# The low part of the value weights: from GpSimd to VectorE, behind the centring, with the query rows normalised in between

## The chip, the cores and the metric
The kernel runs on the 8 cores of one Trainium2 chip. Each core has a TensorE (PE in the profile), a VectorE (DVE), a ScalarE (ACT), a GpSimd (POOL), and SyncE (SP), which here issues all the transfers. The metric is the device time of the slowest core in microseconds: 297.3 us as the median of three runs of the kernel before (296.98 to 297.3).

## What is computed
One layer over a sequence of 2048 tokens of width 512, in fp32. The tokens are normalised (mean and deviation, no weights); an attention with 32 heads of 16 and an expert network are computed from the normalised tokens and added to the input. Cut to what matters here:

```python
xn = (x - mean(x)) / sqrt(var(x) + 1e-5)
q, k, v = (xn @ W.T for W in (Wq, Wk, Wv))         # 32 heads of 16; q, k rotated
gate = q . mean of k over each chunk of 64 keys     # 4 best chunks per query and head, own chunk always
p = softmax(q k^T / 4 over the allowed keys)
o = p @ v; o = o * rms(o) * o_norm_weight * sigmoid(xn @ Wg1.T @ Wg2.T)
out = x + o @ Wo.T + selected_expert(xn)            # one of 8 experts of rank 64 per token
```

## The kernel before
Each core owns 256 queries (four chunks of 64) and computes keys and values of all 2048 tokens for itself, so there is no traffic between cores. The order of the keys differs by core, the core's own tokens first. The tokens stand in four blocks of 512.

Products that need more than one pass's precision are made of three: an operand is split into a high part, its rounding to fp32r, made on ScalarE, and a low part, the difference, made on VectorE or GpSimd; then high x high, low x high and high x low are summed on TensorE. `xh`/`xl` are these parts of a block of transposed tokens (two slots; `token_high`, `token_low`), `wh`/`wl` those of the weights, with slot 0 for the keys and slot 1 for the values.

The layer norm is folded into the weights: the mean of each weight column is subtracted (`weight_mean` on TensorE, then `centre` for the keys in four steps and `centre_pair` for the values in two, on VectorE), and the deviations are applied later, for the keys through the rotary tables (`fold`, after TensorE has `spread` the deviations over a bank), for the values as ScalarE's scale at the evacuation (`v_copy`). The query rows alone are normalised themselves: `statistics(0)`, `inverse_deviations(0)` and `normalise_queries` (L1319) on VectorE, then TensorE turns them (`turn_queries`, L655) and ScalarE copies them out (`query_rows`).

Every engine's order is written out by hand, and semaphores hold the engines together. The stretch that the change touches:

- TensorE: the projection of keys of block 0 (`project_first(0)`, `project_keys(1, ...)`, L682) with `weight_mean(1)` between them, `spread(0)` (L646), `turn_queries` (L655), then four value tiles (`v_tile(0)` to `v_tile(3)`, L710, 12 matmuls each), and then block 1. The first value tile waits for both low parts of the value weights (`wlv_done` 2). The second writes `ROW_BANK` and so waits for `fold(0)`. The fourth writes the first one's bank and so waits for the first `v_copy`.
- ScalarE: `deviations(0)`, the high parts of the value weights (L1129, two of 128x1024), those of the tokens of block 1 (L1085), `query_rows`, `high(0)` (it waits for the rotation's sums), `v_copy(0)` (L1106).
- VectorE: `statistics(0)`, `inverse_deviations(0)`, `normalise_queries()` (L1319), `centre_pair(0)` and `(1)` (L1297), `token_low(1, k)` four times (L1369), `fold(0)` (L1328), `rotate(0)`, `rotate(1)`, `key_sums(0)` (L1395), `statistics(1)` (L1303), `key_sums(1)`.
- GpSimd: first the low parts of the value weights (L1675), two instructions of 128x1024, then a memset of ones beside the values (L1682; the values lie over the raw weights, so it waits for all low parts), then the rotation's sums (L1690, L1691), the second and third parts of the keys (L473, L463).
- SP: the weights, the tokens of block 0, `load_x(0)`, tables, then `load_xt(1)` (L495). When the queries are turned (`tp_done`), `load_x(1)` (L490), the queries' side, `load_xt(2)`. Then the store of unit 0 (L549, it waits for `lowest(0)` on GpSimd), `load_x(2)`, a table, the store of unit 1, `load_xt(3)` (L495).

Block 3's tokens, once landed, pass through ScalarE and a last part on GpSimd to the widened weights of the low-rank product (L1700), for which `low_rank` (L723) on TensorE waits. Behind it come the query projections (L694) and `project_keys(8, ...)` (L682), the first projection unit of the last block.

Of the kernel before, what the change touches and what calls it, by code (L numbers as in the profile page):

```python
# [20 lines left out]
KT = D // P  # L21
# [152 lines left out]
def build(nc, x, xt, xq, wqkv, wlr, wg2, wo, wa, wb, onorm, br, rope, ropeq, krows, cbias, fut, perm, identf, identb, tri,  # L174
# [7 lines left out]
    with ExitStack() as ctx:  # L182
# [1107 lines left out]
        def _(dve):  # L1290
# [4 lines left out]
            def centre_pair(i):  # L1295
                dve.wait_ge(w_mean, 2)
                nc.vector.tensor_tensor(raw[:, 1, 2 * i:2 * i + 2, :], raw[:, 1, 2 * i:2 * i + 2, :],  # L1297
                                        ps[:, W_MEAN[1], :].unsqueeze(1).broadcast_to((P, 2, D)), ALU.subtract).then_inc(w_centred, 1)
# [17 lines left out]
            def normalise_queries():  # L1316
                dve.wait_ge(ln_inv, 1)
                for t in range(QT):
                    cp = nc.vector.tensor_scalar(x_sb[:, t, :], x_sb[:, t, :], mv[:, t, 0:1], rstd[:, 0, t:t + 1],  # L1319
                                                 ALU.subtract, ALU.mult)  # L1320
                cp.then_inc(xq_ready, 1)
# [39 lines left out]
            def weight_low(k):  # L1361

                dve.wait_ge(wh_done, k + 1)
                nc.vector.tensor_tensor(wl[:, 0, k, :], raw[:, 0, k, :], wh[:, 0, k, :].bitcast(F32), ALU.subtract).then_inc(wl_done, 1)

            def token_low(b, k):
                n = KT * b + k
                dve.wait_ge(xh_done, n + 1)
                nc.vector.tensor_tensor(xl[:, b % 2, k, :], xt_sb[:, k, :], xh[:, b % 2, k, :].bitcast(F32),  # L1369
                                        ALU.subtract).then_inc(x_split, 1)  # L1370
# [36 lines left out]
            dve.wait_ge(sqrt_loaded, 1)  # L1407
            statistics(0)
            inverse_deviations(0)
            normalise_queries()  # L1410
            centre_pair(0)
            centre_pair(1)
            for k in range(KT):
                token_low(1, k)
            fold(0)
# [254 lines left out]
        @block.gpsimd  # L1670
        def _(pool):

            for i in range(2):
                pool.wait_ge(wh_done, KT + i + 1)
                nc.gpsimd.tensor_tensor(wl[:, 1, 2 * i:2 * i + 2, :].rearrange("p k n -> p (k n)"),  # L1675
                                        raw[:, 1, 2 * i:2 * i + 2, :].rearrange("p k n -> p (k n)"),
                                        wh[:, 1, 2 * i:2 * i + 2, :].rearrange("p k n -> p (k n)").bitcast(F32),
                                        ALU.subtract).then_inc(wlv_done, 1)

            pool.wait_ge(wlv_done, 2)  # L1680
            pool.wait_ge(wl_done, KT)
            nc.gpsimd.memset(v4[:, :, :, HD:VW], 1.0).then_inc(ones_set, 1)  # L1682
# [183 lines left out]
```

## Time and profile before

| | |
|---|---|
| median of three runs | 297.3 us (296.98 to 297.3) |
| the profiled execution's own time | 295.69 us |
| its span on the slowest core (core 4) | 293.9 us |
| spans of the eight cores | 289.6 to 293.9 us |
| PE busy | 280.6 us, 95% |
| DVE busy | 229.5 us, 78% |
| ACT busy | 178.3 us, 61% |
| POOL busy | 103.8 us, 35% |
| first 92 us | projections, the stretch of the change at 20 to 45 us |
| behind it | gates, experts, then the loop over 32 heads |

Times in the trace count from the span's start on each core, in microseconds. A busy share is an average over the whole span; matmuls are pipelined, so a busy TensorE is not one at its peak. Where a row of a timeline has a bracket, it gives the idle time of that engine ahead of the row and what ended it.

### The profile page before, as it was taken

To read this page: it belongs to the slowest core of one execution; us is meant where nothing else is said; L and a number is where in the kernel's file an instruction comes from. 1 tells how busy PE (TensorE), PEld (TensorE's weight loads), DVE (VectorE), ACT (ScalarE), POOL (GpSimd) and SP (SyncE) were. 2 spreads that over 40 slices of the span, in tenths; PEclk is the share of its full clock that TensorE was granted. 3 is DMA by queue.
4 is the path that set the end of the run, shared out by engine and by line. 5 is a ranking of instruction groups with operands and counts; after the bars stand their busy time and mean duration, and the time that the engine had idled before them with its cause. 6 is when DMAs were issued, how large, how long until landed. Compare 5 with 4: busy or idle time off the path is not lost.

```text
span 293.9 us, 8949 instructions; the slowest of 8 cores (289.6 to 293.9 us)
## 1 busy us (share of the span) xinstructions
PE 280.6 (95%) x3636; PEld 216.8 (74%) x3636; DVE 229.5 (78%) x673; ACT 178.3 (61%) x261; POOL 103.8 (35%) x93
## 2 busy tenths in 40 slices
PE   8699699999979999999999999999999999999995
PEld 8377588888867887788357777778777787777763
DVE  0548895883599955998689999899988999888673
ACT  2422426334413427564168898989989899999740
POOL 0000768477359995436538010411022003301010
PEclk9889799999999999999999999999999999999999
DMA  6997391899840683898972434234432444331001
GB/s 129 230 279 229 104 326 47 136 240 213 269 170 0 175 212 80 153 338 185 182 256 86 109 109 109 71 99 109 112 107 69 102 109 110 95 86 43 2 2 71
DMA packets 23016, 40.82 MB, mean 139 GB/s; under 512 B 4672, under 2 KB 12672, under 8 KB 22144
## 3 DMA queue, kind: packets, MB, share of 16 engines
q1 hardware_dynamic: 22976, 40.25, 52.6%
q8 instruction: 29, 0.48, 0.7%
q14 instruction: 11, 0.09, 0.1%
HBM read 32.64 MB, written 7.60 MB: 137 GB/s over the span
## 4 chain that ended last, share of the span: by engine, by line
PE 66%; DMA 11%; DVE 9%; SPq 4%; POOL 3%; ACT 3%; issue 3%; DVEq 0%; POOLq 0%
PE ps L795 13%; PE ps L839 13%; PE ps L825 9%; DMA qstack<-xt 6%; PE ps L710 6%; PE ps L815 5%; DMA qstack<-x 4%; PE ps L682 4%; PE ps L767 3%; PE ps L935 3%; PE ps L694 2%; PE ps L925 2%; PE ps L1012 2%; DVE arena L1303 2%; POOL arena L463 1%
## 5 line engine op out<-in xcount | busy, mean ns | idle before, releaser
L1236 ACT ACTIVATE arena<-ps 128x1024 f32<-128x1024 f32 (+1 forms) x96 | 88.0, 919 | 11.5 <-PE ps L815 7.9
L795 PE MATMUL ps<-kstack,qstack 127*32 127x512 bf16 x640 | 82.4, 384 | 0.2
L1530 DVE TENSOR_REDUCE arena<-ps 128x1 f32<-128x512 f32 x96 | 62.9, 691 | 10.4 <-PE ps L795 10.3
L839 PE MATMUL ps<-arena,vall 128*17 128x256 f32 (+3 forms) x1024 | 65.0, 307 | 0.0
L839 PEld LDWEIGHTS ps<-arena,vall 128*17 128x17 f32 x1024 | 41.7, 96 | 11.0 <-ACT arena L1236 0.8
L1526 DVE CUSTOM_DVE_ANT_0 ps<-ps,tri_sb 128x512 f32<-128x512 f32 x64 | 43.9, 691 | 4.4 <-PE ps L795 4.4
L795 PEld LDWEIGHTS ps<-kstack,qstack 127*32 127x32 bf16 x640 | 25.3, 94 | 9.4 <-DVE arena L1530 2.8
L825 PE MATMUL ps<-qstack,kstack 128*128 128x128 bf16 (+3 forms) x384 | 30.8, 225 | 0.3 <-ACT arena L1236 0.3
L825 PEld LDWEIGHTS ps<-qstack,kstack 128*128 128x128 bf16 x384 | 24.5, 98 | 8.9 <-issue 8.0
L710 PE MATMUL ps<-wh,xh 128*128 128x512 f32 x64 | 26.4, 412 | 2.6 <-POOL wl L1675 2.6
L1748 POOL TENSOR_TENSOR arena<-arena 128x256 f32<-128x256 f32 x7 | 4.3, 614 | 60.4 <-ACT arena L1257 60.4
L1369 DVE TENSOR_TENSOR xl<-qstack,xh 128x512 fp32r<-128x512 f32 x16 | 15.0, 980 | 13.6 <-ACT xh L1085 13.6
L710 PE MATMUL ps<-wh,xl 128*128 128x512 f32 x64 | 25.4, 398 | 0.0
L710 PE MATMUL ps<-wl,xh 128*128 128x512 f32 x64 | 25.4, 397 | 0.0
L1114 ACT CAST arena<-arena 128x1024 bf16<-128x1024 f32 x8 | 8.3, 1043 | 27.6 <-POOL arena L1691 27.6
L815 PE MATMUL ps<-qstack,kstack 128*32 128x256 bf16 x512 | 23.6, 273 | 0.0
L682 PE MATMUL ps<-xh,wh 128*128 128x512 f32 x56 | 22.6, 404 | 0.0
L682 PE MATMUL ps<-xl,wh 128*128 128x512 f32 x56 | 21.8, 390 | 0.0
L682 PE MATMUL ps<-xh,wl 128*128 128x512 f32 x56 | 21.8, 390 | 0.0
L1209 ACT COPY qstack<-ps 32x512 bf16<-32x512 bf16 (+1 forms) x32 | 17.6, 551 | 6.6 <-PE ps L767 5.8
L463 POOL TENSOR_TENSOR arena<-arena 128x1024 bf16<-128x1024 f32 (+1 forms) x9 | 17.9, 1989 | 8.8 <-ACT arena L1119 8.3
L480 POOL TENSOR_SCALAR maskq<-arena 128x256 bf16<-128x256 f32 x7 | 7.5, 1069 | 38.1 <-DVE arena L1498 37.8
(193 smaller groups left out, 551.8 us busy)
## 6 DMA issues: line engine op xcount, KB each, us to landing
k_parts<-arena SPq DMA_DIRECT2D x16, 384.0 KB, 6.4
kstack<-k_parts SPq DMA_DIRECT2D x32, 192.0 KB, 3.2
qstack<-x SPq DMA_DIRECT2D x4, 1024.0 KB, 11.2
kstack<-k_parts SPq DMA_DIRECT2D x32, 128.0 KB, 3.1
qstack<-xt SPq DMA_DIRECT2D x3, 1024.0 KB, 10.5
arena<-rope SPq DMA_DIRECT2D x4, 512.0 KB, 12.8
kstack<-k_parts SPq DMA_DIRECT2D x32, 64.0 KB, 3.1
vall<-wqkv SPq DMA_DIRECT2D x4, 256.0 KB, 5.1
```

The costliest lines, as they stand in the source:

```text
L463: ops.tensor_tensor(parts[:, v % 4, :, 2, 0:wd], rot[:, v % 4, :, 0:wd], parts[:, v % 4, :, 1, 0:wd], ALU.subtract).then_inc(lo_done, 1)
L682: mm = pe.matmul(pbank(u, half), a[:, 0, k, m * P:(m + 1) * P], b[:, n % 2, k, :], start=(k == 0 and a is wh and b is xh), stop=(k == KT - ...
L710: mm = pe.matmul(ps[:, V_BANKS[t % len(V_BANKS)], :], a[:, n % 2, k, at:at + P], b[:, 1, k, :], start=(k == 0 and a is xh and b is wh), st ...
L795: mm = pe.matmul(o, qstack[0:P - 1, h, q0:q0 + 32], kstack[0:P - 1, h % RING, key:key + BW], start=True, stop=True, tile_position=(0, at))
L815: mm = pe.matmul(dst[32 * r:32 * r + 32, at:at + q1 - q0], kstack[:, h % RING, k0:k0 + 32], qstack[:, h, q0:q1], start=True, stop=(j > 1), ...
L825: mm = pe.matmul(dst[:, at:at + q1 - q0], kstack[:, h % RING, j * P:(j + 1) * P], qstack[:, h, q0:q1], start=True, stop=(j > 1))
L839: mm = pe.matmul(PV[32 * r:32 * r + VW, q0:q1], v4[:, h, j, :], prob[:, i % PROBS, at:at + q1 - q0], start=(j in PV_FIRST), stop=(j in PV_ ...
L1209: nc.scalar.copy(qstack[KR:P, h:heads[-1] + 1:2, :], MISCB[KR:P, 0:NQ * len(heads)].rearrange("p (h c) -> p h c", c=NQ)).then_inc(misc_rea ...
L1236: nc.scalar.activation(prob[:, i % PROBS, 0:WIDTH[g]], s2_pair(i)[:, 0:WIDTH[g]], ACT.Exp, scale=float(HD) ** -0.5).then_inc(exp_done, 1)
L1369: nc.vector.tensor_tensor(xl[:, b % 2, k, :], xt_sb[:, k, :], xh[:, b % 2, k, :].bitcast(F32), ALU.subtract).then_inc(x_split, 1)
L1526: nc.vector.tensor_tensor_reduce(out=S1[i % 2], in0=S1[i % 2], in1=tri_sb[:], scale=1.0, scalar=-SENT, op0=ALU.add, op1=ALU.max, accum_out ...
L1530: nc.vector.tensor_reduce(mxp[:, h % 2, n:n + 1], S1[i % 2], AX.X, ALU.max).then_inc(s1_read, 1)
```

## The change
The two subtractions that form the low part of the value weights leave GpSimd's queue, where they were the first work, and become `value_low(0)` and `value_low(1)` on VectorE, with the same operands and the same semaphores. On VectorE `normalise_queries` moves from ahead of the two `centre_pair` to behind them, and the two `value_low` stand between it and `token_low(1, k)`. GpSimd's memset of the ones stays first on its queue and still waits for all low parts. Nothing else changes; the same numbers are computed.

```diff
+            def value_low(i):
+
+                dve.wait_ge(wh_done, KT + i + 1)
+                nc.vector.tensor_tensor(wl[:, 1, 2 * i:2 * i + 2, :].rearrange("p k n -> p (k n)"),
+                                        raw[:, 1, 2 * i:2 * i + 2, :].rearrange("p k n -> p (k n)"),
+                                        wh[:, 1, 2 * i:2 * i + 2, :].rearrange("p k n -> p (k n)").bitcast(F32),
+                                        ALU.subtract).then_inc(wlv_done, 1)
+
...
             dve.wait_ge(sqrt_loaded, 1)
             statistics(0)
             inverse_deviations(0)
-            normalise_queries()
             centre_pair(0)
             centre_pair(1)
+            normalise_queries()
+            value_low(0)
+            value_low(1)
             for k in range(KT):
                 token_low(1, k)
             fold(0)
...
         @block.gpsimd
         def _(pool):
 
-            for i in range(2):
-                pool.wait_ge(wh_done, KT + i + 1)
-                nc.gpsimd.tensor_tensor(wl[:, 1, 2 * i:2 * i + 2, :].rearrange("p k n -> p (k n)"),
-                                        raw[:, 1, 2 * i:2 * i + 2, :].rearrange("p k n -> p (k n)"),
-                                        wh[:, 1, 2 * i:2 * i + 2, :].rearrange("p k n -> p (k n)").bitcast(F32),
-                                        ALU.subtract).then_inc(wlv_done, 1)
-
             pool.wait_ge(wlv_done, 2)
             pool.wait_ge(wl_done, KT)
             nc.gpsimd.memset(v4[:, :, :, HD:VW], 1.0).then_inc(ones_set, 1)
```

## Rows read from the trace of the kernel before

**Rows 1.** The list of cores: span and mean granted TensorE clock.
```profile
core 4: 293.9 us, clock 0.987
...
core 7: 293.8 us, clock 0.987
```

**Rows 2.** Chain that ended last (start us, us, what), core 4, then core 7.
```profile
92.38 5.66 PE ps L682 x24
...
92.19 5.66 PE ps L682 x24
```

**Rows 3.** Timelines of core 4, all engines: start us, us, instructions, idle before.
```profile
17.58 0.56 SPq L495 DMA_DIRECT2D qstack<-xt  x1
...
27.60 2.18 ACT L1129 CAST wh<-vall 128x1024 fp32r<-128x1024 f32 x2 [2.41 <-DVE vall L1297]
...
30.30 1.04 PE L655 MATMUL ps<-idf,qstack 128*128 128x128 f32 x8
...
30.33 5.29 DVE L1369 TENSOR_TENSOR xl<-qstack,xh 128x512 fp32r<-128x512 f32 x4 [1.63 <-ACT xh L1085]
...
31.36 0.39 SPq L490 DMA_DIRECT2D qstack<-x  x1
...
33.93 0.80 PE L710 MATMUL ps<-wh,xh 128*128 128x512 f32 x1 [2.60 <-POOL wl L1675]
...
42.93 0.69 ACT L1106 ACTIVATE vall<-ps,arena 128x512 f32<-128x512 f32 x1
...
82.30 1.99 PE L723 MATMUL ps<-xnq,arena 128*128 128x256 f32 x8 [1.13 <-POOL arena L1700]
```

**Rows 4.** Windows of core 4; after the engines PEclk, DMA share, GB/s.
```profile
33.93:37.06 3.13, 3.13 (x8) 2.48 (x8) 3.10 (x5) 0.00 (x0) 1.01 (x1) 0.51 0.90 266
37.06:46.50 9.44, 9.44 (x42) 7.62 (x41) 9.06 (x18) 3.33 (x4) 7.15 (x5) 1.00 0.87 279
```

**Rows 5.** Chain that ended last, core 4, VectorE's stretch and the last tokens.
```profile
25.43 1.00 DVE qstack L1319 x2
26.44 2.27 DVE vall L1297 x2
...
35.62 1.14 DVE arena L1328
...
43.20 2.39 DVE arena L1303 x4
...
56.99 19.09 DMA qstack<-xt
```

**Rows 6.** Timelines of core 4, GpSimd and VectorE, instructions that set prices.
```profile
28.73 5.14 POOL L1675 TENSOR_TENSOR wl<-vall,wh 128x1024 fp32r<-128x1024 f32 x2 [28.28 <-ACT wh L1129]
33.93 1.01 POOL L1682 MEMSET vall<- 128x512 f32 x1
...
76.75 2.50 DVE L1369 TENSOR_TENSOR xl<-qstack,xh 128x512 fp32r<-128x512 f32 x4 [7.72 <-ACT xh L1085]
...
127.88 1.22 DVE L1517 TENSOR_TENSOR wl<-xnq,wh 128x1024 fp32r<-128x1024 f32 x1
```

**Rows 7.** Timelines of core 7, VectorE and TensorE.
```profile
24.18 2.35 DVE L1297 TENSOR_TENSOR vall<-vall,ps 128x1024 f32<-128x1024 f32 x2 [0.94 <-PE ps L635]
...
31.79 0.50 PE L710 MATMUL ps<-wh,xh 128*128 128x512 f32 x1 [0.39 <-POOL wl L1675]
...
41.53 0.50 PE L710 MATMUL ps<-wh,xh 128*128 128x512 f32 x1 [1.15 <-ACT vall L1106]
...
81.38 3.68 PE L723 MATMUL ps<-xnq,arena 128*128 128x256 f32 x8 [2.33 <-POOL arena L1700]
```

**Rows 8.** Chain that ended last, core 7.
```profile
33.49 1.14 DVE arena L1328
```

**Rows 9.** DMA issues of core 4 by line, KB, us to landing: 17:19, 31:31.7.
```profile
qstack<-xt SPq DMA_DIRECT2D x1, 1024.0 KB, 10.5
...
qstack<-x SPq DMA_DIRECT2D x1, 1024.0 KB, 7.7
```

## The prediction

> **What bounds the kernel now.** I read the list of cores first. Core 4 ends last with 293.9 us, core 7 is a tenth of a microsecond shorter [rows 1]. Then the chain of work that ended last, on both. TensorE starts the key projection of the last token block (the second-last projection unit, L682) at 92.38 us on core 4 and at 92.19 on core 7 [rows 2]. From there to the end it is 293.9 - 92.38 = 201.5 us on the one and 293.8 - 92.19 = 201.6 on the other. So what decides which core is last, and how late, is decided before 92 us; the attention loop behind it can be taken as a constant of 201.6 us, since the change touches nothing in it. The question is how much earlier that L682 starts.
>
> Ahead of it there are two chains, and the reader should keep them apart.
>
> The first is TensorE's own. On core 4 it ends turning the queries at 30.30 + 1.04 = 31.34 us and then stands idle for 2.60 us until GpSimd has formed the low part of the value weights; the first value tile starts at 33.93 [rows 3]. Behind the idle stretch the granted clock is 0.51 for 3.13 us, the lower of the two levels (1.2 GHz), with 8 matmuls where the next stretch at the full clock has 42 in 9.44 us [rows 4].
>
> The second chain is VectorE's, and it runs on longer. On core 4: the two query rows are normalised from 25.43 us, the two centring steps follow from 26.44, then the low parts of the second token block, and the folding of the rotary tables (L1328) starts at 35.62 [rows 5]. The four token parts take 5.29 us [rows 3], and GpSimd is working on the value weights meanwhile, from 28.73 for 5.14 us; the same four instructions of the fourth block, with GpSimd idle, take 2.50 us, where each of them is the same shape [rows 6]. Behind the fold come the rotation on VectorE, its sums on GpSimd, ScalarE's cast, and the first evacuation of values, at 42.93 us for 0.69 [rows 3]. The fourth value tile needs the bank that this evacuation frees. On core 7 TensorE visibly waits 1.15 us for it, at 41.53 us, although there it had waited only 0.39 us for GpSimd [rows 7]. So the removed wait is not the last one: a tile later TensorE meets VectorE's chain.
>
> **The change part by part.** On VectorE, counted from the point at which the deviations are inverted (25.43 us on core 4). Before: 1.00 us for the normalising, and the fold starts at 35.62, so 10.19 us in all [rows 5]. After:
> 1. centring, two instructions: 2.27 us [rows 5], to 27.70.
> 2. normalising, two instructions: 1.00 us [rows 5], to 28.70. Nothing new is waited for.
> 3. value low part, two instructions of 128x1024. They need ScalarE's casts of the centred halves, 2.18 us for both, and these start when the first centring is done [rows 3]. Before, they started 1.17 us behind the start of the centring (27.60 against 26.44), so after they start at 26.6 and end at 28.8: the normalising in between covers the first cast, and the second is done when its subtraction is due at 29.85. For the price, VectorE's subtraction of the same shape and types elsewhere is 1.22 us busy [rows 6]; half of the four token parts gives 1.25. Two cost 2.3, between 2.27 (the centring pair) and 2.5. To 31.0.
> 4. four token parts, uncovered by GpSimd now: 2.50 us less the overlap of one into the next, 2.45, to 33.45. ScalarE's casts ahead of them are also 0.8 us earlier, and the tokens they read were issued at 17.58 and took 10.5 us to land, so 28.1, before the 28.9 at which they are wanted [rows 3, 9].
> The sum is 2.27 + 1.00 + 2.3 + 2.45 = 8.0 us against 10.19: this chain gains 2.2 us on core 4, although VectorE has been given 2.3 us more to do, since 2.8 us of its four token parts was waiting.
>
> One instruction's price is open: GpSimd's memset of the ones, 1.01 us [rows 6]. It moves from 33.93 to about 31.0. It lay beside the token parts before and lies beside them after, so its effect is in the old sum as well. I bound it by 0 and 1.0 us and take 0. A step that is dropped from GpSimd cannot slow its queue: it next has the rotation sums, which wait for VectorE in both kernels.
>
> Of the GpSimd slowdown the Trainium skill has a rule (SBUF — State Buffer, "Who interferes with whom"): a VectorE instruction with two SBUF inputs and a GpSimd instruction that reads SBUF exclude each other for a whole instruction, and one that only writes doesn't take part. The 5.29 against 2.50 us agrees with the first half. By the second half the memset costs nothing and the gain is 2.2 us on core 4; if a memset blocked as well it would be 1.2.
>
> On core 7 the gain is smaller. There the tokens of block 0 were in early, VectorE finished normalising and then stood idle 0.94 us until TensorE had the mean of the value weights; the centring starts at 24.18 and the fold at 33.49, 9.31 us later [rows 7, 8]. The normalising was free, covered by that idle time. After the change it stands behind the centring and is paid: 24.18 + 8.0 = 32.2, a gain of 1.3 us.
>
> On TensorE, core 4. The queries are turned from 30.30 [rows 3]; they are normalised by 28.70, so 1.6 us of cover are left. The next load of tokens on SP's queue, and ten more issues behind it, hang on that turning: issued at 31.36 before [rows 3], the same after. The value weights are ready at 31.0, TensorE at 31.34: the idle 2.60 us goes, and with it the low clock. A value tile is 12 matmuls, at 9.44 / 42 = 0.225 us each [rows 4] 2.7 us for the tile, and the first ends at 34.05. The second needs the folded table (ROW_BANK): 33.45 + 1.14 [rows 5] = 34.6, a new wait of 0.55 us. The third ends at 40.0. The fourth needs the evacuation, which was over at 43.62 and comes 2.2 us earlier, 41.4: a second wait, 1.4 us. So TensorE gains 2.2 us, what VectorE's chain gives, and not the 2.6 us of the wait plus the clock's share, which is 8 x (3.13 / 8 - 0.225) = 1.3 us. On core 7 the same way: 1.3 us.
>
> Behind that everything runs off the same chain. The sums and the store of unit 0, its SP waits, and the load of the last transposed tokens (L495, issued at 56.99, 19.09 us to land [rows 5]) all follow from VectorE's, and so shift by the same amount. The load of x for the second statistics took 7.7 us from 31.36, landing at 39.1; the statistics began at 43.20 and will at 41.0, so it is in time [rows 3, 5, 9].
>
> So core 4 ends at 293.9 - 2.2 = 291.7, core 7 at 293.8 - 1.3 = 292.5, and core 7 is last: 1.4 us less in the profiled execution, whose own time was 295.69 (its span and 1.8 us around it), so 294.3. The median of the runs shown is 297.3, 1.6 above the profiled one. Which kind of core is last in those isn't shown; if of core 4's kind 2.2 are gained, if of core 7's 1.3. I take 1.7: 295.6 us.
>
> **The rivals.** (a) The load takes it back. The last transposed tokens take 19.09 us to land on core 4 [rows 5], beside the stores of the key parts, and the low-rank product (L723) waits for what comes out of them: 1.13 us on core 4, 2.3 on core 7 [rows 3, 7]. If the landing doesn't move, L723 stays at 82.30 on core 4 and nothing is gained: 297.3. For it: core 7 waits there though it was ahead. Against: what it shares the DMA engines with are the stores of the first two units, issued just ahead of it on the same queue (SP's), and these move with VectorE's chain, so the burst as a whole moves.
> (b) The same with the clock, the slower side. TensorE now comes to L723 up to 2.2 us sooner and idles 1.1 + 2.2 = 3.3 us on core 4. On core 7, behind 2.3 us of idling, the eight matmuls of L723 took 3.68 us instead of core 4's 1.99 [rows 3, 7]. If the landing moves by less than 1.0 us, core 4 idles over 2.3 and pays 1.7 us it doesn't pay now, for at most 1.0 gained: 0.7 to 1.7 slower, 298.0 to 299.0.
> (c) GpSimd was not what slowed the token parts. Then they stay at 5.29, the sum is 2.27 + 1.00 + 2.3 + 5.29 = 10.9 against 10.19 and 9.31: core 4 0.7 and core 7 1.6 us later, 298.9. Against: the 2.50 us with GpSimd idle.
> (d) The fourth tile's bank isn't a limit on the slowest cores and TensorE keeps the whole 2.6 + 1.3 = 3.9 us: 293.4. Core 7's 1.15 us speaks against.
> (e) The change doesn't do what it says, because the late step is the first load of x itself and not what follows it: then core 4's kind gains all the same, since its fold is counted from that landing. I give it nothing of its own.
>
> **How the numbers follow.** The forecast, 1.3 to 2.6 us faster, has 0.74. (a) has 0.13, of which 0.03 fall just on the faster side; (b) 0.05, (c) 0.03, (d) 0.05. The smallest difference a measurement of this kernel tells from none is about 0.2%, 0.6 us. Faster 0.74 + 0.03 + 0.05 = 0.82, same 0.10, slower 0.08. The range reaches from 294.3 (2.6 us with 0.4 for the spread between executions) to 297.2, half into (a).
>
> **What the profile would show.** The token parts at 31 us on VectorE in about 2.5 us; GpSimd without work until its memset; the fold near 33.4 on a core whose statistics began at 21.86. TensorE's idle time ahead of the first value tile gone, with short ones ahead of the second (for the fold) and the fourth (for ScalarE), and the granted clock at 1.0 through them. The last transposed tokens issued some 2 us earlier and landing as much earlier. If instead the wait ahead of L723 has grown by what was gained, (a) or (b) holds. Token parts still over 5 us would mean (c). A late first load of x, behind which the normalising ends later than TensorE's turn, would make step 2 cost time.

## The result, and the profile after

The changed kernel takes 294.75 us (median; 293.52 to 295.66 where nothing disturbed it), the kernel before 296.95 in the same comparison. The ratio is 0.9946, with a 95% interval of 0.9924 to 0.9968: 0.54% faster, where the forecast was 295.6 against 297.3, 0.57%. The two medians by themselves are 2.2 us apart, a ratio of 0.9926, which is inside the same interval, near its edge. The profiled execution fell by less: its own time is 295.09 against 295.69, its longest span 293.3 against 293.9. Both differences have to be explained, and they have different causes.

From the list of cores of the changed kernel (span, mean granted TensorE clock). Core 2 is now last:

```profile
core 2: 293.3 us, clock 0.994
```

The chain that ended last, changed kernel, core 2 (start us, us, what):

```profile
24.95 2.35 DVE vall L1297 x2
27.30 0.92 DVE qstack L1319 x2
28.22 2.27 DVE wl L1369 x2
30.48 0.88 DVE xl L1377 x2
31.61 1.28 DVE xl L1377 x2
32.89 1.14 DVE arena L1328
...
54.28 20.67 DMA qstack<-xt
```

In the changed file the two value parts have line 1369, the token parts 1377 (1369 before), GpSimd's memset 1685 and its copy ahead of the low-rank product 1703 (1700 before). The chain reads as the prediction wrote it: centring, normalising, value low part, token parts, fold. From the start of the centring to the fold it is 32.89 - 24.95 = 7.94 us, where 8.0 was forecast and where the kernel before had 9.31 on core 7 [rows 7, 8]. The load of the last transposed tokens takes 20.67 us from issue to landing.

The timeline of the same core shows what lies beside what (start us, us, instructions, idle before):

```profile
24.95 2.35 DVE L1297 TENSOR_TENSOR vall<-vall,ps 128x1024 f32<-128x1024 f32 x2 [0.99 <-PE ps L635]
27.21 1.00 DVE L1319 TENSOR_SCALAR qstack<-qstack,arena 128x512 f32<-128x512 f32 x2
28.13 2.35 DVE L1369 TENSOR_TENSOR wl<-vall,wh 128x1024 fp32r<-128x1024 f32 x2
30.40 2.49 DVE L1377 TENSOR_TENSOR xl<-qstack,xh 128x512 fp32r<-128x512 f32 x4
30.54 1.01 POOL L1685 MEMSET vall<- 128x512 f32 x1 [30.09 <-DVE wl L1369]
31.13 1.04 PE L655 MATMUL ps<-idf,qstack 128*128 128x128 f32 x8
31.93 0.48 PE L710 MATMUL ps<-wh,xh 128*128 128x512 f32 x1
32.81 1.21 DVE L1328 TENSOR_TENSOR arena<-arena,ps 128x1024 f32<-128x1024 f32 x1
40.93 0.50 PE L710 MATMUL ps<-wh,xh 128*128 128x512 f32 x1 [0.57 <-ACT vall L1106]
43.78 0.39 PE L682 MATMUL ps<-xh,wh 128*128 128x512 f32 x1
...
81.15 1.99 PE L723 MATMUL ps<-xnq,arena 128*128 128x256 f32 x8 [2.71 <-POOL arena L1703]
```

The token parts take 2.49 us with the memset beside them, 5.29 before with the value low part beside them [rows 3]. The value low part starts without a wait. TensorE goes into the first value tile at 31.93 with no idle time, where it had 2.60 us on core 4 [rows 3], and the granted clock behind is 1.00 (the upper level), where it was 0.51 [rows 4]. The fourth tile waits 0.57 us for ScalarE's evacuation. The clock is also 1.00 at L723, behind a wait of 2.71 us. The clock stands in the windows of the same core (from and to, length, us and instructions of PE, PEld, DVE, ACT, POOL; PEclk, DMA share, GB/s):

```profile
31.50:34.50 3.00, 3.00 (x18) 2.58 (x16) 2.96 (x5) 1.14 (x3) 0.05 (x1) 1.00 0.15 20
...
79.00:83.20 4.20, 2.05 (x9) 1.82 (x10) 4.17 (x8) 0.00 (x0) 3.38 (x5) 1.00 0.88 245
```

**A yardstick for the rest.** A sharper measure than the span is the moment at which TensorE starts the keys of block 1, the first L682 behind the value tiles (43.78 us above). Before, it lies 44.39 - 24.18 = 20.21 us behind the start of the centring on core 7, and 46.51 - 25.43 = 21.08 behind the start of the normalising on core 4. The two are counted from different points because the cores are of two kinds. On one kind (core 7) the centring waits until TensorE has the means of the value weights, which some of the expectations below call the key means. On the other (core 4) the first tokens came late, and VectorE's chain runs on without a wait as soon as it has inverted the deviations.

```profile
44.39 0.39 PE L682 MATMUL ps<-xh,wh 128*128 128x512 f32 x1
```

```profile
46.51 0.39 PE L682 MATMUL ps<-xh,wh 128*128 128x512 f32 x1
```

(core 7 of the kernel before first, then core 4.) In the changed kernel the centring comes first on either kind: it is 43.78 - 24.95 = 18.83 us on core 2, whose centring waited for the means, and 18.86 on core 7, whose tokens came late. So the chain gave 20.21 - 18.83 = 1.38 us to a core that the means bound and 21.08 - 18.86 = 2.22 to one with late tokens. The forecast said 1.3 and 2.2.

**Where the rest went.** The table follows single cores from the fold on. All are starts in their timelines, in us.

| | fold L1328 | wait ahead of L723 | L723 | turn of the logits L729 | end |
|---|---|---|---|---|---|
| before, core 4 | 35.55 | 1.13 | 82.30 | 92.09 | 293.9 |
| before, core 7 | 33.41 | 2.33 | 81.38 | 91.89 | 293.8 |
| after, core 2 | 32.81 | 2.71 | 81.15 | 90.96 | 293.3 |
| after, core 7 | 32.99 | 0 | 78.52 | 87.97 | 290.4 |

From the fold to L723, less the wait, it is 82.30 - 35.55 - 1.13 = 45.62, then 45.64, 45.63 and 45.53 us: the same in both kernels. Of the three quantities that move, the fold is 2.74 us earlier between the two last cores (35.55 to 32.81), but the wait is 1.58 us longer (1.13 to 2.71), and behind L729 there are 202.3 us instead of 201.8. So of 2.74 us this pair of cores keeps 2.74 - 1.58 - 0.02 - 0.53 = 0.6 (the 0.02 lies between L723 and L729). These are two different cores, each the last of its own execution, and part of the 2.74 is that core 2 got its first tokens earlier. The average over all eight cores is fairer: the fold is 2.53 us earlier (34.49 to 31.96), the wait ahead of L723 grew from 0.78 to 1.12, the stretch behind L729 from 201.9 to 202.3, and the mean span fell by 1.76 (292.52 to 290.76). The statistics, which the change doesn't touch, also start 0.68 us earlier (20.50 to 19.82). How much of that passed on to the fold isn't shown, since on six of the eight cores of the changed kernel the centring waited for TensorE and not for them; so the change's own part of the 1.76 lies between 1.1 and 1.8.

### The profile page after: what moved, and what is told of

Read it like the earlier page. It is cut to its first block, busy times and chain, and to the rows that moved or that the text cites. A ratio compares the mean times of both kernels' runs of the same rounds, so it can differ in the third digit from the quotient of the medians.

```text
span 293.3 us, 8949 instructions; the slowest of 8 cores (289.1 to 293.3 us)
## 1 busy us (share of the span) xinstructions
PE 278.8 (95%) x3636; PEld 214.8 (73%) x3636; DVE 229.4 (78%) x675; ACT 178.1 (61%) x261; POOL 98.5 (34%) x91
## 4 chain that ended last, share of the span: by engine, by line
PE 62%; DVE 10%; DMA 10%; POOL 10%; issue 4%; ACT 2%; SPq 2%; POOLq 0%; DVEq 0%
PE ps L795 13%; PE ps L839 13%; PE ps L825 9%; DMA qstack<-xt 7%; PE ps L815 5%; POOL arena L473 3%; PE ps L710 3%; PE ps L767 3%; PE ps L935 3%; POOL arena L463 3%; PE ps L668 3%; DMA vall<-wqkv 3%; PE ps L635 2%; PE ps L925 2%; PE ps L1012 2%
## 5 line engine op out<-in xcount | busy, mean ns | idle before, releaser
L1540 DVE TENSOR_REDUCE arena<-ps 128x1 f32<-128x512 f32 x96 | 62.9, 691 | 10.3 <-PE ps L795 10.3
L710 PE MATMUL ps<-wh,xh 128*128 128x512 f32 x64 | 25.7, 401 | 0.6 <-ACT vall L1106 0.6
L682 PE MATMUL ps<-xh,wh 128*128 128x512 f32 x56 | 22.6, 404 | 0.0
L1377 DVE TENSOR_TENSOR xl<-qstack,xh 128x512 fp32r<-128x512 f32 x16 | 12.2, 807 | 12.7 <-ACT xh L1085 12.7
L682 PE MATMUL ps<-xl,wh 128*128 128x512 f32 x56 | 21.8, 390 | 0.0
L682 PE MATMUL ps<-xh,wl 128*128 128x512 f32 x56 | 21.8, 390 | 0.0
L463 POOL TENSOR_TENSOR arena<-arena 128x1024 bf16<-128x1024 f32 (+1 forms) x9 | 17.9, 1986 | 9.8 <-ACT arena L1119 9.0
## 6 DMA issues: line engine op xcount, KB each, us to landing
arena<-rope SPq DMA_DIRECT2D x4, 512.0 KB, 12.9
```

The costliest lines, as they stand in the source:

```text
L463: ops.tensor_tensor(parts[:, v % 4, :, 2, 0:wd], rot[:, v % 4, :, 0:wd], parts[:, v % 4, :, 1, 0:wd], ALU.subtract).then_inc(lo_done, 1)
L682: mm = pe.matmul(pbank(u, half), a[:, 0, k, m * P:(m + 1) * P], b[:, n % 2, k, :], start=(k == 0 and a is wh and b is xh), stop=(k == KT - ...
L710: mm = pe.matmul(ps[:, V_BANKS[t % len(V_BANKS)], :], a[:, n % 2, k, at:at + P], b[:, 1, k, :], start=(k == 0 and a is xh and b is wh), st ...
L1540: nc.vector.tensor_reduce(mxp[:, h % 2, n:n + 1], S1[i % 2], AX.X, ALU.max).then_inc(s1_read, 1)
```

## The experiments

**GpSimd or the order?** The change does two things, so each was made alone. The normalising behind the centring, GpSimd keeping the value low part:

```diff
             inverse_deviations(0)
-            normalise_queries()
             centre_pair(0)
             centre_pair(1)
+            normalise_queries()
             for k in range(KT):
```

> The kernel before with only the order changed: the query rows are normalised behind the centring, the low part of the value weights stays on GpSimd. Theory (VectorE's chain sets the end, and its token parts are slowed by GpSimd's two subtractions): the token parts still take about 5.3 us; on cores whose centring waits for TensorE's mean the fold starts 9.3 us after the centring, as before, so nothing is gained there; on cores with a late first load of x the fold comes 1.0 us earlier. Time between 0 and 1.0 us less than before, ratio 0.997 to 1.000. Rival (the gain came from taking GpSimd's start forward and so cutting TensorE's wait ahead of the first value tile): that wait shrinks by 1.0 us on every late core and the time falls by about 1 us, ratio 0.9965 or less, near to half of the whole change and more.

And the value low part on VectorE, the normalising left where it was:

```diff
             inverse_deviations(0)
             normalise_queries()
             centre_pair(0)
             centre_pair(1)
+            value_low(0)
+            value_low(1)
             for k in range(KT):
```

(with GpSimd's loop taken out, as in the change).

> The changed kernel with the query rows normalised ahead of the centring, as in the kernel before: only the engine is changed. Theory: on cores with a late first load of x the sum is the same, 1.00 + 2.27 + 2.3 + 2.45 = 8.0 us; on cores where the centring waits for TensorE's mean the normalising is covered again, the fold starts 7.0 us after the centring instead of 7.9, the last transposed tokens are issued 0.9 us earlier, and TensorE's wait ahead of the fourth value tile (0.57) goes. So 0.3 to 0.9 us less than the changed kernel, ratio to the kernel before 0.991 to 0.994. Rival (the normalising has to stand between the centring and the low parts to cover ScalarE's casts): VectorE idles 0.5 us or more ahead of the low parts, and the time is that of the changed kernel or longer.

The changed kernel ran beside them:

> The changed kernel once more, beside its variants on the same chip, so that they can be set against it. Ratio to the kernel before 0.9946 as measured, inside 0.992 to 0.997. On each core the fold starts 7.9 us after the first centring starts, and TensorE waits 0.5 to 1.0 us ahead of the fourth value tile. The slowest core is one that waits over 1.5 us for GpSimd ahead of the low-rank product, behind a landing of the last transposed tokens of 20 us or more.

On that chip the kernel before took 298.23 us, and cores 0 to 3 had a mean granted clock of 0.96 to 0.98 in nearly every execution of every kernel. The changed kernel took 296.72 (ratio 0.9941, 0.9893 to 0.9988), the order alone 297.50 (0.9961, 0.9933 to 0.9990), the engine alone 297.12 (295.56 to 298.31, no interval). The times did not tell the parts apart. The changed kernel's last cores there, 2 and 3 with 294.3 us, had no wait ahead of L723, where over 1.5 us was expected, so on that chip the landing didn't set the end. And the order alone had done something in its trace that neither theory said. So all were run again on another chip (before: 296.08), with sharper expectations. What these call the block's load is the load of x ahead of the first statistics.

> The kernel before with only the normalising behind the centring; GpSimd keeps the value low part. By the chain of block 1 alone it should be 0 to 0.6 us slower than before on cores bound by the key means and 0.3 us faster on those with a late block, so nothing that can be told: ratio 0.998 to 1.002. Rival: its 0.39% gain in the first comparison was real and comes from elsewhere in the kernel; then the ratio is again 0.995 to 0.997.

> The value low part on VectorE behind the centring, the normalising left ahead of the centring as before. Theory: the keys of block 1 follow 18.4 us behind the centring on cores bound by the key means and 18.9 us behind the last moment of the block's load on the others, against 18.85 for both in the changed kernel, so this takes the changed kernel's time or up to 0.4 us less. Rival: the order is worth something by itself, and this is 0.3 us or more above the changed kernel.

> The changed kernel once more, beside the next three on one chip. Theory: it is 0.5 to 0.6% faster than the kernel before on this chip (some 295.3 where before takes 297.0), as in the two comparisons so far. Rival: the gain lies in how transfers happen to land, and then the ratio differs from those by more than 0.3%.

Measured: order alone 296.50, ratio 0.9995 (0.9968 to 1.0021); engine alone 294.54, 0.9950 (0.9924 to 0.9975); both together, the change, 294.44, 0.9944 (0.9920 to 0.9967). The gain is the engine's. The order alone gives nothing that can be told, and its first 0.39% did not come back. (On the throttled chip cores 0 to 3 of the order alone had a mean granted clock of 0.972 to 0.979 in the profiled execution, those of the changed kernel 0.965 to 0.972, so how long the clock was down differed between kernels. That this made the 0.39% is argued, not shown.) In its timeline, core 7:

```profile
24.25 2.32 DVE L1297 TENSOR_TENSOR vall<-vall,ps 128x1024 f32<-128x1024 f32 x2
26.49 3.07 DVE L1319 TENSOR_SCALAR qstack<-qstack,arena 128x512 f32<-128x512 f32 x2
26.60 5.18 POOL L1675 TENSOR_TENSOR wl<-vall,wh 128x1024 fp32r<-128x1024 f32 x2 [26.16 <-ACT wh L1129]
29.48 4.65 DVE L1369 TENSOR_TENSOR xl<-qstack,xh 128x512 fp32r<-128x512 f32 x4
```

The normalising, 1.00 us where GpSimd is idle [rows 5], takes 3.07 us. Of its two instructions only the second is slow (same kernel, same core, the line's instructions by themselves; ns least, median, most):

```profile
L1319 DVE TENSOR_SCALAR qstack<-qstack,arena x2: 540/1578/2616, 26.5 to 26.9; 128x512 f32<-128x512 f32 x2
```

In the kernel before the two take 539 and 546 ns:

```profile
L1319 DVE TENSOR_SCALAR qstack<-qstack,arena x2: 539/542/546, 25.4 to 25.9; 128x512 f32<-128x512 f32 x2
```

GpSimd's first subtraction started at 26.60 and ran for about half of 5.18 us, to some 29.2. The second normalising was issued at 26.9 and ended at 26.49 + 3.07 = 29.56, as if its 0.54 us began only when GpSimd's first was nearly over. So the blocking isn't confined to subtractions of two tensors. The Trainium skill says why this can be (SBUF — State Buffer, "Who interferes with whom"): a `tensor_scalar` can run in a mode that uses both port pairs, and then whichever of the two engines issues first holds the shared pair for its whole instruction. The 540 against 2616 ns agrees with the second half of this; which mode the instruction ran in no row shows. By the records GpSimd's first subtraction began while VectorE's first normalising still ran (26.60 us, before 27.03) and wasn't held up itself.

In the engine alone the value low part and the token parts keep their prices, and the normalising stands ahead of the centring, covered where the centring waits for the means of the value weights. Core 3:

```profile
22.22 1.00 DVE L1319 TENSOR_SCALAR qstack<-qstack,arena 128x512 f32<-128x512 f32 x2
23.71 2.35 DVE L1297 TENSOR_TENSOR vall<-vall,ps 128x1024 f32<-128x1024 f32 x2 [0.49 <-PE ps L635]
26.05 2.36 DVE L1369 TENSOR_TENSOR wl<-vall,wh 128x1024 fp32r<-128x1024 f32 x2
28.32 2.49 DVE L1377 TENSOR_TENSOR xl<-qstack,xh 128x512 fp32r<-128x512 f32 x4
30.73 1.21 DVE L1328 TENSOR_TENSOR arena<-arena,ps 128x1024 f32<-128x1024 f32 x1
41.73 0.39 PE L682 MATMUL ps<-xh,wh 128*128 128x512 f32 x1
```

Fold 7.02 us behind the centring, keys 18.02 behind it (18.83 in the change; 18.4 was expected). On core 7, with late tokens, they came 45.05 - 26.14 = 18.91 behind the inverted deviations, as expected. The 0.8 us on the first kind of core don't show in the time, 294.54 against 294.44: in the profiled execution seven of the eight cores were of the late kind, the two that ended last among them.

**Is it VectorE's chain that decides, all of it?** On a third chip each token part of block 1 was done twice, once more into a part of the rotary buffer that isn't used yet:

```diff
             for k in range(KT):
+                dve.wait_ge(xh_done, KT + k + 1)
+                nc.vector.tensor_tensor(rot[:, 2 + k // 2, k % 2, :], xt_sb[:, k, :], xh[:, 1, k, :].bitcast(F32), ALU.subtract)
                 token_low(1, k)
```

> The changed kernel with each of the four token low parts of block 1 preceded by the same subtraction into a spare place, 2.4 us more on VectorE ahead of the fold; nothing is added to what TensorE's first value tile waits for. Theory (VectorE's chain is the bound behind the change): TensorE waits about 2.4 us longer in all, ahead of the second and the fourth value tile, its first key projection of block 1 comes 2.4 us later against the centring (21.2 to 21.3 us instead of 18.85), and the time rises by 2.4 us, ratio to the kernel before 1.000 to 1.006. Rival (the gain was TensorE's wait for the value weights, which stays away here): the projection comes at most 1 us later and the ratio stays below 0.998.

Measured: 296.45 us against 295.96 before, ratio 1.0033 (1.0010 to 1.0055). The timeline of core 4:

```profile
23.05 2.35 DVE L1297 TENSOR_TENSOR vall<-vall,ps 128x1024 f32<-128x1024 f32 x2 [1.52 <-PE ps L635]
...
34.59 0.50 PE L710 MATMUL ps<-wh,xh 128*128 128x512 f32 x1 [1.56 <-DVE arena L1328]
41.45 0.50 PE L710 MATMUL ps<-wh,xh 128*128 128x512 f32 x1 [1.12 <-ACT vall L1106]
44.31 0.39 PE L682 MATMUL ps<-xh,wh 128*128 128x512 f32 x1
```

The keys of block 1 come 21.26 us behind the centring, 2.4 later than in the change, for four instructions of 0.6 us: the whole cost passes through, though none of these four results is read by TensorE. The time agrees: from the change's 0.9944 or 0.9946 on the other chips to 1.0033 here is 0.9%, 2.6 us. The 2.4 us of VectorE's own work eat more than the change gave.

**And is the wait at the first value tile worth anything by itself?** The wait was put back, for another condition: the first tile also waits for the third token part.

```diff
+                    pe.wait_ge(x_split, KT + 3)
```

> The changed kernel with a wait put back ahead of TensorE's first value tile: it waits for the third token low part of block 1 too. That gives TensorE 0.3 to 0.4 us of idle time there on cores whose centring waited for the mean, 1.0 to 1.3 us on cores with a late first load of x. Theory: the wait ahead of the fourth tile shrinks by the same amount (0.57 and 1.11 us in the changed kernel), the first key projection of block 1 stays at 18.85 us behind the centring, within 0.2. Rival (TensorE's own wait sets the end): that distance grows by the whole wait, 0.3 to 1.3 us.

One execution, 293.84 us. Core 1 (all lines are one further down in this file):

```profile
24.18 2.35 DVE L1298 TENSOR_TENSOR vall<-vall,ps 128x1024 f32<-128x1024 f32 x2 [1.15 <-PE ps L635]
31.67 0.47 PE L711 MATMUL ps<-wh,xh 128*128 128x512 f32 x1 [0.26 <-DVE xl L1378]
43.04 0.39 PE L682 MATMUL ps<-xh,wh 128*128 128x512 f32 x1
```

The keys stay 43.04 - 24.18 = 18.86 us behind the centring, and 18.83 to 18.86 on all eight cores, with 0.26 us of waiting put in on seven of them (a little under the 0.3 expected) and 1.08 on the eighth. The first tile itself starts 0.51 us later against the centring than on core 2 above (7.49 us for 6.98). What is put in at the first tile is taken off at the fourth (0.57 us on core 2 above; here no tile behind the first has an idle time ahead of it). This was small beside the 2.60 us that the change removed, so it shows the exchange, not its limit. The limit is in the next trace.

**The kernel before once more**, for the yardstick:

> The kernel before once more, for its trace on the same chip as the variants. From the point at which the deviations are inverted (late first load of x) or the centring starts (centring waiting for TensorE's mean) to TensorE's first key projection of block 1: 21.1 us on the late kind, 20.2 us on the other, as in the first trace of this kernel. If the chip grants some cores 0.81 of the full clock in the first 80 us, as it did to variants, the kernel before shows it too.

294.52 us, one execution. The keys came 20.21 us behind the centring on core 4, which the means bound, and 21.08 to 21.19 behind the start of the normalising on six others: both as in the first trace, and no core was granted 0.81. But on core 2, which ended last with 292.7 us, they came 22.43 behind the normalising (24.85 us) and 21.51 behind the centring:

```profile
33.34 0.79 PE L710 MATMUL ps<-wh,xh 128*128 128x512 f32 x1 [2.85 <-POOL wl L1675]
...
47.28 0.39 PE L682 MATMUL ps<-xh,wh 128*128 128x512 f32 x1
```

and from its windows (columns as above):

```profile
33.34:39.47 6.13, 6.13 (x14) 4.78 (x15) 6.09 (x10) 0.00 (x0) 1.71 (x2) 0.50 0.97 270
```

Behind a wait of 2.85 us the granted clock stayed at 0.50 for 6.13 us, twice as long as on core 4 of the first trace (0.51 for 3.13 us [rows 4]). No tile behind the first waits, and VectorE's fold is at its usual distance (9.19 us behind the centring). There TensorE's own wait and low clock were the later of the two chains, by 1.3 us. So on one of the sixteen cores traced of the kernel before, and it was the last of its execution, the exchange had reached its limit.

**The landing of the last tokens.** On the changed kernel's last core it took 20.67 us from issue and TensorE waited 2.71 for what follows from it. Its load was moved on SP's queue ahead of the two stores of unit 1, 384 KB each (the second unit of token block 0; one expectation below calls them four stores of block 1):

```diff
             load_rope(2)
-            store_parts(1)
             load_xt(3)
+            store_parts(1)
             sp.wait_ge(ln_step, 3 * 3)
```

> The changed kernel with one pair exchanged in SP's queue: the load of the last transposed tokens goes ahead of the store of unit 1. Theory (behind the change the slowest core is set by that landing, which queues behind the stores): the load is issued within 0.3 us of where it was, but without 768 KB ahead of it, which move at about 150 GB/s, so it lands 3 to 5 us earlier; TensorE's wait ahead of the low-rank product (up to 2.7 us) goes on every core, and the time falls by 1 to 2.5 us below the changed kernel, ratio to the kernel before 0.986 to 0.992. Rival (the landing is limited by all of the core's transfers together, whatever their order, or the wait only moves to a later place): the landing moves by under 1 us, or TensorE waits as long at the query projections, and the ratio stays at 0.993 to 0.997.

By the list of DMA issues the load now lands in 13.2 us on core 6 and in 13.5 on core 0; ScalarE, busy until then, begins to cast it 14.0 and 15.6 us behind the issue. No core waits ahead of L723. Yet the time was 296.57 us, the changed kernel's 296.72 beside it. This ran on the chip with the throttled die, and there it is TensorE that is late. Windows of core 0 of this kernel:

```profile
60.00:64.00 4.00, 4.00 (x17) 3.34 (x16) 3.93 (x11) 3.06 (x5) 2.17 (x2) 0.81 0.82 156
...
72.00:76.00 4.00, 4.00 (x21) 3.50 (x20) 3.25 (x3) 0.02 (x1) 3.06 (x3) 0.81 1.04 341
```

The granted clock is 0.81 in these stretches, neither of the two levels, and from the keys of block 1 to L723 this core takes 81.04 - 43.54 = 37.5 us, where all cores of the first run of the next kernel, which runs at 1.00 there, take 34.5. The wait was also short in the changed kernel on this chip: 0.29 us on average over its cores. So this run couldn't answer the question, and the load's move was joined with the engine alone and run on the two other chips:

> Both variants that stood to gain in one kernel: low part of the value weights on VectorE with the query rows normalised ahead of the centring, and the load of the last transposed tokens ahead of the store of unit 1. Theory: fold 7.0 to 7.1 us behind the centring, no wait of TensorE for GpSimd ahead of the low-rank product on any core, the first key projection of block 1 18.4 us behind a centring that waited and 18.9 behind the inverted deviations otherwise; the time is 0.3 to 2.5 us below the changed kernel, ratio to the kernel before 0.986 to 0.993. Rival (TensorE runs into a lower granted clock where it no longer waits, or another core's late first load decides): both waits are gone in the trace and the ratio is still that of the changed kernel, 0.993 to 0.996.

> The value low part on VectorE with the normalising left ahead of the centring, and the transposed load for block 3 issued ahead of the four stores of block 1. Theory: the landing of that load (20.67 us after its issue on the changed kernel's slowest core, with 2.71 us of waiting in TensorE's low-rank products behind it) set that core's end; with it gone, and with no normalising behind the centring on cores that the key means bound, this is 0.9 to 1.5 us below the changed kernel on the same chip, some 0.3 to 0.5%. Rival: the low-rank wait was only on some cores of some runs, and the whole is within 0.2% of the changed kernel.

293.14 us against 295.96 (ratio 0.9918, 0.9889 to 0.9948), then 294.34 against 296.08 (0.9934, 0.9909 to 0.9959), the change beside the second at 0.9944. The wait ahead of L723 was gone on all eight cores the first time and on seven the second. But the second run shows no gain over the change that can be told, where 0.3 to 0.5% was expected. Its core 5, which ended last with 292.6 us:

```profile
70.83 5.21 POOL L463 TENSOR_TENSOR arena<-arena 128x1024 bf16<-128x1024 f32 x2
...
70.79 6.58 DVE L1377 TENSOR_TENSOR xl<-qstack,xh 128x512 fp32r<-128x512 f32 x4 [3.31 <-ACT xh L1085]
...
78.68 1.89 PE L723 MATMUL ps<-xnq,arena 128*128 128x256 f32 x8
81.17 3.69 PE L694 MATMUL ps<-xnq,arena 128*128 128x256 f32 x16 [0.60 <-DVE kstack L1397]
86.59 3.69 PE L694 MATMUL ps<-xnq,arena 128*128 128x256 f32 x16 [1.73 <-DVE kstack L1397]
```

The tokens land early enough for their four parts to fall beside GpSimd's subtractions for the third parts of the keys (L463), and take 6.58 us. In the kernel before, and in the change (75.62 us, 2.50 on core 2), they fell into a stretch in which GpSimd was idle [rows 6]. VectorE's rotation is then late, and TensorE waits 0.60 + 1.73 us for it instead. It is the change's own contention, one block further on. The stretch from L723 to L729 is 90.21 - 78.68 = 11.5 us on this core, 9.8 on core 2 of the changed kernel. Averaged over eight cores it is 10.3 us against 9.7 in the changed kernel on the same chip, so 0.6 of the 0.8 us that the shorter wait ahead of L723 gave (1.00 to 0.17) went there.

## Why the prediction was right, and where it wasn't

1. **VectorE's chain** (8.0 us for 10.19 and 9.31; gains of 2.2 and 1.3): right in its lengths. 7.94 us measured, keys of block 1 2.2 and 1.4 us earlier, and the four doubled subtractions show that the chain passes its length on whole. The reason given for the gain, that 2.8 us of the token parts was waiting, is only a part of it: 2.3 us of work came, so that alone would give 0.5. The rest is the 1.63 us for which VectorE stood idle ahead of the token parts, until ScalarE had their high parts [rows 3]; the value low part now fills it. The sum has this right, since it leaves that idle time out, but doesn't name it. The value low part took 2.27 for 2.3 and its cover by the two casts held; the token parts took 2.49 unslowed.
2. **The memset costs 0, not 1.0 us**: right in size. The four token parts took 2.49 us with it beside them and 2.50 with GpSimd idle [rows 6]. The Trainium skill's rule that an instruction that only writes doesn't take part (SBUF — State Buffer, "Who interferes with whom") agrees.
3. **TensorE gains only what VectorE's chain gives, not 3.9 us**: right on fifteen of the sixteen cores traced of the kernel before, and so on both that the prediction was made from. Rival (d), in which the fourth tile's bank is no limit and the clock's share counts, is what core 2 of the second trace shows, for 1.3 us. That the clock is worth nothing beside VectorE's chain was taken from an execution in which it stayed low for 3.13 us, and doesn't hold where it stays low for 6.13. In the order alone that first wait is shortened to 0.4 to 1.1 us, and with the token parts doubled it is gone, and neither kernel gains anything, so the bulk of the change's gain isn't this. The sizes of the two new waits were right for one sort of core only. Forecast were 0.55 us for the fold and 1.4 for the evacuation. On the changed kernel's cores there was no wait for the fold and 0.56 to 0.97 for the evacuation, since TensorE turned the queries later against VectorE than on core 4 before (31.30 against 25.16, so 6.1 us behind the inverted deviations on core 7; 4.9 on core 4 then [rows 3, 5]). Core 3 of the changed kernel's run beside the second order alone has the forecast's pattern, 0.56 and 1.11. For the time it made no difference: what isn't waited at one tile is waited at the next.
4. **Behind the chain everything shifts rigidly, the last load too**: this step failed in part. Between the last cores the load was issued 2.71 us earlier (54.28 for 56.99) and landed 1.13 earlier (74.95 for 76.08), but the last core is last because its landing was long, so that pair overstates it. Over the eight cores it was issued 2.5 us earlier (55.85 to 53.36) and ScalarE's cast of it began 2.1 earlier (74.54 to 72.48). Rival (a), priced as all or nothing, holds by 1.58 us between the last cores and by 0.34 on the average core. Even the 0.34 isn't clear of the spread: the mean wait ahead of L723 was 0.78 and 0.34 us in the two traces of the kernel before, 1.12 and 1.00 in two of the change, and 1.16 in the order alone. Rival (b), the clock falling behind that wait, did not happen on the last core: behind 2.71 us of idling the granted clock of core 2 was 1.00 and the eight matmuls took 1.99 us, though behind 2.33 us on core 7 they had taken 3.68 [rows 7]. So the profiled execution gained 0.6 us, not 1.4. Rival (b) did happen on core 0 of the second engine alone, which ended last there: behind 1.95 us of idling the eight matmuls took 3.42 us.
5. **The end as a constant** (201.6 us behind L682): off by 0.4. Behind L729 it is 201.9 us on average in the kernel before, 202.0 in its second trace and in the second order alone, but 202.3 to 202.4 in the change, the engine alone, and the engine with the load moved. Most of that is one place. GpSimd's last two subtractions for the third parts of the queries (L463, 128x512) follow each other without idle time in the kernel before and stand apart in the change; behind them come the rotation sums of the last block, VectorE's sums of the keys (L1403) and TensorE's turn of them (L847). Core 4 before, then core 2 after:

```profile
104.95 2.49 POOL L463 TENSOR_TENSOR arena<-arena 128x512 bf16<-128x512 f32 x2
113.83 0.61 PE L847 MATMUL ps<-idf,ksum 128*32 128x128 f32 x4
```

```profile
103.82 1.17 POOL L463 TENSOR_TENSOR arena<-arena 128x512 bf16<-128x512 f32 x1
105.48 1.17 POOL L463 TENSOR_TENSOR arena<-arena 128x512 bf16<-128x512 f32 x1 [0.49 <-POOL arena L463]
113.03 0.61 PE L847 MATMUL ps<-idf,ksum 128*32 128x128 f32 x4 [0.22 <-DVE ksum L1403]
```

 From L729 to L847 it is 21.74 us on the first and 22.07 on the second. The two subtractions are joined on all eight cores of both traces of the kernel before and of the second order alone, and 0.5 us apart on all eight in the first and the third trace of the change, where TensorE waits 0.22 to 0.28 us ahead of L847. They are apart in the second engine alone and with the token parts doubled too. So it goes with the subtractions leaving GpSimd's queue, 70 us earlier. Why GpSimd pauses there no row shows, and it stays open.
6. **The forecast itself** (1.7 us off 297.3, 295.6): 0.57% against 0.54% measured. It came nearer than its steps deserve. The chain gave 1.4 to 2.2 us, and steps 4 and 5 took back 0.34 and 0.39 on average, which leaves 0.7 to 1.5; the ratio times 296.95 is 1.6 us, with 0.95 to 2.3 in its interval. I had subtracted nothing for steps 4 and 5. What the low clock of step 3 cost some cores of the kernel before comes on top, and how often it does isn't known. The 1.7 I took for the mix of the two kinds of core lies inside the same interval. Which kind ends last how often the traces, a few executions, don't settle. The absolute time was 0.85 us too high, 0.35 of it since the kernel before itself came to 296.95 in the larger comparison. That the forecast lies so near the ratio is in part luck. Rival (c) is out by the token parts' 2.49 us and by the order alone, where they take 4.65 and the gain is gone.

## What to carry to other kernels

When an engine's chain is slow because another engine works on the same memory beside it, moving that work onto the slow engine can shorten its chain: here 2.3 us of work came, 1.6 us of it into time in which the engine had stood idle, and 2.8 us of waiting in the token parts went. Price such a move from a stretch of the same trace in which the other engine is idle, and then ask where else the two will meet; a transfer that lands earlier may bring them together again, as 2.50 us became 6.58 here. Price a load that follows by the spread of its landings over all cores and not by the one core that ended last: here it took 16.7 to 20.7 us in one execution. And a wait that one trace shows to cost nothing may be the longer chain on another core: look at all eight, and at more than one execution.

## What was unexpected of the hardware

- GpSimd's subtraction holds up a VectorE instruction with one tensor and two scalars as well, for as long as its own instruction runs: 0.54 us became 2.62.
- The load of 1 MB (the last transposed tokens) took 16.7 to 20.7 us from issue to landing on the cores of the first traces of both kernels, behind the two stores of unit 1. In the later traces with the same order on SP's queue it took 12.9 to 20.9, so the spread is wide. Ahead of those stores it took 10.3 to 15.4 on 23 cores of 24, and 19.6 on the other.
- On one chip the cores of one die were granted a clock of 0.81 in several stretches between 29 and 114 us, on two or more cores of the other die between 60 and 78 us as well, and 0.99 to 1.00 from 120 us on. That hid what a faster load could give. The Trainium skill knows such a third level, under dense matmuls on several cores of a die (TensorE: Matmul & The Clock Gate, "Seeing it yourself"), held while the load lasts. The 0.81 agrees with it. That it comes and goes with TensorE as busy as before does not: on core 0 of the load's move it is 0.81 from 60 to 76 us, 1.00 from 78 to 90 and 1.00 from 120 to 200, with TensorE busy for 99% of each; and on the other chips, with eight cores at the same work, the mean granted clock was 0.986 to 1.00 in the profiled executions.
- Idle time of 2.3 us was followed by the lower clock on one core and 2.7 us was not on another. The length of the idle stretch alone didn't decide it. Nor was the lower clock held equally long: 3.13 us behind 2.60 us of idling, 6.13 behind 2.85.
- Taking two subtractions off GpSimd's queue at 28 us put a pause of 0.5 us between two others at some 104 us, on every core (2.48 us for the pair before, 0.49 idle and 2 x 1.17 after).
